# A two-batch decoder kernel: quantiser in halves, gamma and beta on two tiles at once, the last experts' sum on VectorE

### What is the reference?

```python
def fp4_quant_dequant(x):                # blocks of 16 along the row
    scale = jnp.maximum(jnp.max(jnp.abs(xb), axis=-1, keepdims=True) / 6.0, 1e-12)
    xn = xb / scale
    idx = jnp.searchsorted(_MID, jnp.abs(xn))
    return (_GRID[idx] * jnp.sign(xn) * scale).reshape(shape)
...
gate, y = fp4_linear(x, w_gate), fp4_linear(x, w_up)      # quantise x, multiply
out0 = fp4_linear(_silu(gate) * y, w_down)
...
h = x + y                                # second layer's self attention
x3 = (h - mu) * jax.lax.rsqrt(var + LN_EPS) * gamma + beta
x4 = _layernorm(x3_residual)             # x3_residual = the layer's input x + x3
...
y_all = jnp.einsum('bsd,eod->bseo', x, expert_w) + expert_b   # eight experts
out = y_all[top1] * weights              # the kernel sums all eight, seven with weight zero
```

### What does the change do?

The feed-forward's quantiser runs on tiles 0 and 1 and then on tiles 2 and 3; TensorE transposes each half into a bank of its own, ScalarE evacuates each, and the gate's matmuls of a half wait for that half. In the norm with gamma and beta, VectorE normalises tiles 0 and 1 and ScalarE tiles 2 and 3, and VectorE multiplies by gamma and adds beta over two tiles in one instruction. The sum of the last tile's experts of sequence 1 is done by VectorE at the head of norm7 instead of by GpSimd in y3. Semaphores are renamed or added (rfq_ready becomes rfq_g4_ready).

```diff
@@ -239,7 +239,8 @@
         kv1_ps, krot_ready, vblk_ready, kxT_ps, kxT_ready, kblk_ready = (
             sem("kv1_ps"), sem("krot_ready"), sem("vblk_ready"), sem("kxT_ps"), sem("kxT_ready"), sem("kblk_ready"))
         wq_ready, wT_ps, wT_ready = sem("wq_ready"), sem("wT_ps"), sem("wT_ready")
-        rfq_ps, rfq_ready, perf_ps = sems("rfq_ps"), sems("rfq_ready"), sems("perf_ps")
+        rfq_ps, rfq_g4_ready, perf_ps = sems("rfq_ps"), sems("rfq_g4_ready"), sems("perf_ps")
+        xh_ps, xh_ready = sems("xh_ps"), sems("xh_ready")
         xq_ready, gate_ps, up_ps, silu_done, h_done = sems("xq_ready"), sems("gate_ps"), sems("up_ps"), sems("silu_done"), sems("h_done")
 
         r_ready, n_ready, q_ready, fp4_ready = sems("r_ready"), sems("n_ready"), sems("q_ready"), sems("fp4_ready")
@@ -378,6 +379,8 @@
 
             def expert_sum(t):
                 def unit(b):
+                    if b == B - 1 and t == T - 1:
+                        return
                     TT, h = nc.gpsimd.tensor_tensor, t % 2
                     pool.wait_ge(ya_ready[b], (t + 1) * NE // 2)
                     TT(out=YA[b][:, h, 0:2, :], in0=YA[b][:, h, 0:2, :], in1=YA[b][:, h, 2:4, :], op=ALU.add).then_inc(yc_step[b], 1)
@@ -435,6 +438,12 @@
                 act.wait_ge(var_ready[b], 1)
                 act.wait_ge(c_in, 16)
                 rsqrt_seed(mv[b][:, 0, :, 1], C("eps"), lnv[b][:, 0, :], seed[b][:, 0, :]).then_inc(seed_ready[b], 1)
+
+            def quant_T(b):
+                act.wait_ge(xh_ps[b], 1)
+                copy(XT[2][b][:, 0:TH * P], bank(b, 0)[:, 0:TH * P]).then_inc(xh_ready[b], 1)
+                act.wait_ge(xT_ps[b], 3)
+                copy(XT[2][b][:, TH * P:], bank(b, 3)[:, 0:TH * P]).then_inc(xT_ready[b], 1)
 
             def norm0_end(b):
                 apply(b, 0, held(X[0])(b), XN)
@@ -514,7 +523,7 @@
 
             def perf_q(b):
                 act.wait_ge(rfq_ps[b], 1)
-                nc.scalar.activation(RFQ[b], bank(b, 1)[0:M, :], ACT.Exp, scale=D ** -0.5).then_inc(rfq_ready[b], 1)
+                nc.scalar.activation(RFQ[b], bank(b, 1)[0:M, :], ACT.Exp, scale=D ** -0.5).then_inc(rfq_g4_ready[b], 1)
 
             def gate(b):
                 nc.scalar.preload_act_table(ACT.Silu)
@@ -547,6 +556,13 @@
                     nc.scalar.activation(E1[b][:, t, :], bank(b, t), ACT.Exp, bias=nmx[b][:, t:t + 1],
                                          accum_out=r1[b][:, t:t + 1]).then_inc(e1_ready[b], 1)
                 return unit
+
+            def norm4_end(b):
+                act.wait_ge(norm_ready[b], 5)
+                for t in range(TH, T):
+                    nc.scalar.activation(G4[b][:, t, :], HS[1][b][:, t, :], ACT.Identity, bias=nbias[b][:, 4, t:t + 1],
+                                         scale=rstd[b][:, 4, t:t + 1]).then_inc(rfq_g4_ready[b], 1)
+                seed_of(5)(b)
 
             def x_T(b):
                 act.wait_ge(xT_ps[b], 5)
@@ -600,9 +616,9 @@
             run({"norm0": norm0, "norm0_end": norm0_end, "xn_T": xn_T, "qkv": qkv, "l2": l2, "parts0": parts(0), "parts1": parts(1), "qk_T0": qk_T(0), "qk_T1": qk_T(1), "att": att,
                  "prep_a": prep_a, "prep_b": prep_b, "prep_c0": lambda _: prep_c(0), "prep_c1": lambda _: prep_c(1),
                  "prep_d": prep_d, "out_T": out_T, "out_n": out_n, "out_p": seed_of(1), "norm1_end": applied(1, sub0, X[1]), "perf_T": turned(1),
-                 "perf_q": perf_q, "perf_o": seed_of(2), "norm2_end": applied(2, held(HS[0]), X[2]), "quant_T": turned(2), "gate": gate, "hT0": hT(0), "hT1": hT(1),
+                 "perf_q": perf_q, "perf_o": seed_of(2), "norm2_end": applied(2, held(HS[0]), X[2]), "quant_T": quant_T, "gate": gate, "hT0": hT(0), "hT1": hT(1),
                  "hT2": hT(2), "hT3": hT(3), "d3": seed_of(3), "norm3_end": applied(3, sub2, X[3]), "self_T": self_T, "self_qk": self_qk, "self_s0": self_s(0), "self_s1": self_s(1), "self_s2": self_s(2), "self_s3": self_s(3),
-                 "self_h": seed_of(4), "norm4_end": seed_of(5), "norm5_end": applied(5, held(HS[2]), X[4]), "x_T": x_T, "x_qT": x_qT, "x_s0": x_s(0), "x_s1": x_s(1), "x_pT0": x_pT(0), "x_pT1": x_pT(1),
+                 "self_h": seed_of(4), "norm4_end": norm4_end, "norm5_end": applied(5, held(HS[2]), X[4]), "x_T": x_T, "x_qT": x_qT, "x_s0": x_s(0), "x_s1": x_s(1), "x_pT0": x_pT(0), "x_pT1": x_pT(1),
                  "x_o1": x_o1, "x_oT": x_oT, "x_p": seed_of(6), "norm6_end": applied(6, sub4, X[5]), "moe_T": turned(5), "moe_l": moe_l, "y0": expert_scale(0), "y1": expert_scale(1), "y2": expert_scale(2), "y3": expert_scale(3), "norm7": seed_of(7), "norm7_end": applied(7, held(HS[3]), HS[4], (y_ready, y_ready))})
 
 
@@ -641,8 +657,9 @@
                     newton(y, v, EPS, (nt[b][:, k, 0, :], nt[b][:, k, 1, :]), rstd[b][:, k, :])
                     STT(out=nbias[b][:, k, :], in0=nt[b][:, k, 1, :], scalar=1.5, in1=nt[b][:, k, 2, :], op0=ALU.add,
                         op1=ALU.mult).then_inc(norm_ready[b], 1)
+                    if dst or k == 4:
+                        dve.wait_ge(norm_ready[b], k + 1)
                     if dst:
-                        dve.wait_ge(norm_ready[b], k + 1)
                         for t in range(TH):
                             TS(out=dst[b][:, t, :], in0=src(b)(t), scalar1=mv[b][:, k, t, 0:1], scalar2=rstd[b][:, k, t:t + 1],
                                op0=ALU.subtract, op1=ALU.mult).then_inc(ready[t // TH][b], 1)
@@ -788,9 +805,11 @@
                 norm(b, 2, lambda t: HS[0][b][:, t, :])
 
             def quant(b):
-                wait_x(dve, b, 2)
-                quantise(X[2][b][:, :, :].rearrange("p t (n k) -> p (t n) k", k=BLK),
-                         XQ[b][:, :, :].rearrange("p t (n k) -> p (t n) k", k=BLK), P, T * D // BLK).then_inc(xq_ready[b], 1)
+                for half in range(2):
+                    tt = slice(TH * half, TH * (half + 1))
+                    dve.wait_ge(x_ready[half][b], 3 * TH)
+                    quantise(X[2][b][:, tt, :].rearrange("p t (n k) -> p (t n) k", k=BLK),
+                             XQ[b][:, tt, :].rearrange("p t (n k) -> p (t n) k", k=BLK), P, TH * D // BLK).then_inc(xq_ready[b], 1)
 
             def h(t):
                 def unit(b):
@@ -845,14 +864,18 @@
 
             def norm4_end(b):
                 norm_scale(4)(b)
-                dve.wait_ge(norm_ready[b], 5)
-                dve.wait_ge(xb_ready[b], 2)
-                for t in range(T):
-                    last = STT(out=G4[b][:, t, :], in0=HS[1][b][:, t, :], scalar=mv[b][:, 4, t, 0:1], in1=WM("gamma"), op0=ALU.subtract, op1=ALU.mult)
+                for t in range(TH):
+                    last = TS(out=G4[b][:, t, :], in0=HS[1][b][:, t, :], scalar1=mv[b][:, 4, t, 0:1], scalar2=rstd[b][:, 4, t:t + 1],
+                              op0=ALU.subtract, op1=ALU.mult)
                 settle(last)
-                for t in range(T):
-                    last = STT(out=HS[2][b][:, t, :], in0=G4[b][:, t, :], scalar=rstd[b][:, 4, t:t + 1], in1=XBE[b][:, t, :], op0=ALU.mult, op1=ALU.add)
-                settle(last)
+                for half in range(2):
+                    tt = slice(TH * half, TH * (half + 1))
+                    if half:
+                        dve.wait_ge(rfq_g4_ready[b], 1 + TH)
+                    settle(TT(out=G4[b][:, tt, :], in0=G4[b][:, tt, :], in1=WM("gamma").unsqueeze(1).broadcast_to([P, TH, D]), op=ALU.mult))
+                    if half == 0:
+                        dve.wait_ge(xb_ready[b], 2)
+                    settle(TT(out=HS[2][b][:, tt, :], in0=G4[b][:, tt, :], in1=XBE[b][:, tt, :], op=ALU.add))
                 norm(b, 5, lambda t: HS[2][b][:, t, :])
 
             def x_q(b):
@@ -935,7 +958,14 @@
                 return unit
 
             def norm7(b):
-                norm(b, 7, held(HS[3])(b), lambda t: dve.wait_ge(yb_ready[b], t + 1))
+                if b == B - 1:
+                    t, h = T - 1, (T - 1) % 2
+                    dve.wait_ge(ya_ready[b], T * NE // 2)
+                    settle(TT(out=YA[b][:, h, 0:2, :], in0=YA[b][:, h, 0:2, :], in1=YA[b][:, h, 2:4, :], op=ALU.add))
+                    settle(TT(out=YA[b][:, h, 0, :], in0=YA[b][:, h, 0, :], in1=YA[b][:, h, 1, :], op=ALU.add))
+                    dve.wait_ge(y_step[b], T * NE // 2)
+                    settle(TT(out=HS[3][b][:, t, :], in0=HS[3][b][:, t, :], in1=YA[b][:, h, 0, :], op=ALU.add))
+                norm(b, 7, held(HS[3])(b), lambda t: dve.wait_ge(yb_ready[b], min(t + 1, T - 1 if b == B - 1 else T)))
 
             run({"norm0": norm0, "norm0_end": norm_scale(0, held(X[0]), XN), "l2": l2, "parts0": parts(0), "parts1": parts(1), "qk_T0": qk_T(0), "qk_T1": qk_T(1), "prep_b": prep_b,
                  "prep_w0": lambda _: prep_w(0), "prep_w1": lambda _: prep_w(1), "prep_w2": prep_w2, "prep_e": prep_e, "out_T": out_T,
@@ -1104,29 +1134,33 @@
                 mm(bank(b, 1)[0:M, :], WM("proj"), XT[1][b][:, :]).then_inc(rfq_ps[b], 1)
 
```

(24 more changed lines are left out.)

### Where does the old version spend its time?

One profiled execution on the slowest core, in us unless ns is written; L12 is line 12 of the kernel. 1 busy time (PEld: TensorE's weight loads), 2 busy tenths in 40 slices (PEclk: granted clock), 3 DMA queues, 4 the chain that ended last, 5 costly groups with the idle time before them and its releaser, 6 DMA issues.

```text
span 234.8 us, 2781 instructions
## 1 busy us (share of the span) xinstructions
PE 163.8 (70%) x813; PEld 90.5 (39%) x813; DVE 161.8 (69%) x589; ACT 107.4 (46%) x264; POOL 67.5 (29%) x117
## 2 busy tenths in 40 slices
PE   0605796898899955582597688478657768789930
PEld 0503342344333341451367345434345536534410
DVE  2677988891563257989689767898795354569873
ACT  3555667815456525172452416317254117255542
POOL 2422425411163200002557375032002000025670
PEclk9999999965699985569579659959855555999995
DMA  5940000000000000000000000000000000000003
GB/s 179 273 107 1 0 0 4 0 0 1 3 0 1 3 0 0 0 0 0 0 1 4 0 0 0 0 0 0 4 0 0 0 0 3 0 0 0 1 0 89
DMA packets 3025, 3.97 MB, mean 17 GB/s; under 512 B 169, under 2 KB 2602, under 8 KB 2883
## 3 DMA queue, kind: packets, MB, share of 16 engines
q1 hardware_dynamic: 3011, 3.80, 5.8%
HBM read 3.28 MB, written 0.52 MB: 16 GB/s over the span
## 4 chain that ended last, share of the span: by engine, by line
DVE 44%; PE 39%; ACT 9%; issue 4%; POOL 2%; DMA 1%; ACTq 0%
PE PS L952 29%; PE PS L955 8%; DVE stats L630 5%; DVE mv L633 2%; DVE odd L273 2%; DVE even L659 2%; ACT xbuf L425 2%; DVE hq L660 2%; DVE nt L623 1%; DVE ha L652 1%; DMA xbuf<-x_dram 1%; DVE even L882 1%; DVE hbuf L933 1%; DVE mxx L879 1%; ACT lnv L413 1%
## 5 line engine op out<-in xcount | busy, mean ns | idle before, releaser
L344 POOL TENSOR_SCALAR_AFFINE_SELECT PR<-PR 128x256 f32<-128x256 f32 x32 | 16.4, 517 | 36.8 <-ACT PR L483 36.5
L952 PE MATMUL PS<-PR,odd 128*32 128x512 f32 (+3 forms) x128 | 25.1, 474 | 0.8 <-POOL PR L344 0.5
L483 ACT ACTIVATE PR<-PS 128x1024 f32<-128x1024 f32 (+3 forms) x32 | 21.5, 703 | 8.1 <-PE PS L952 8.1
L952 PE MATMUL PS<-odd 64*128 64x512 bf16 (+4 forms) x80 | 20.4, 414 | 1.5 <-ACT odd L410 1.2
L955 PE MATMUL PS<-cst,even 128*90 128x128 f32 (+1 forms) x56 | 13.8, 406 | 9.7 <-ACT even L563 5.9
L413 ACT ACTIVATE lnv<-mv,cst 128x4 f32<-128x4 f32 x16 | 4.8, 297 | 32.8 <-DVE mv L633 32.8
L410 ACT ACTIVATE even<-PS 128x384 f32<-128x384 f32 (+3 forms) x22 | 11.0, 513 | 17.6 <-PE PS L955 17.6
L358 POOL TENSOR_TENSOR even<-even,hr 128x352 f32<-128x352 f32 x8 | 6.3, 787 | 35.7 <-DVE hr L654 35.7
L952 PE MATMUL PS<-wguT,xtbuf 128*128 128x352 f32 x32 | 13.9, 597 | 3.6 <-ACT xtbuf L410 3.6
L952 PE MATMUL PS<-we,xtbuf 128*128 128x512 f32 x32 | 16.4, 591 | 0.0
L383 POOL TENSOR_TENSOR odd<-odd 128x256 f32<-128x256 f32 x8 | 5.8, 726 | 32.0 <-ACT odd L410 32.0
(11 more groups left out here) (184 smaller groups left out, 389.1 us busy)
## 6 DMA issues: line engine op xcount, KB each, us to landing
wm<-wmid_dram SPq DMA_DIRECT2D x1, 1075.0 KB, 9.2
xbuf<-x_dram SPq DMA_DIRECT2D x2, 256.0 KB, 4.1
we<-wexp_dram SPq DMA_DIRECT2D x1, 512.0 KB, 11.9
out_dram<-hbuf SPq DMA_DIRECT2D x2, 256.0 KB, 2.3
wg<-wgu_dram SPq DMA_DIRECT2D x1, 352.0 KB
ebf<-ebias_dram SPq DMA_DIRECT2D x1, 260.0 KB
cst<-consts_dram SPq DMA_DIRECT2D x1, 217.5 KB, 3.1
wd<-wdn_dram SPq DMA_DIRECT2D x1, 176.0 KB, 10.0
```

The source lines that it names most:

```text
L344: nc.gpsimd.affine_select(out=p, in_=p, pattern=[[0, 2], [1, P]], compare_op=ALU.is_ge, fill=0.0, base=0, channel_multiplier=-1).then_inc( ...
L483: nc.scalar.activation(PR[:, n % SLOTS, :, 0:w], PS[:, 2 * (n % 2):2 * (n % 2) + 2, 0:w], ACT.Exp, scale=8.0).then_inc(exp_done, 1)
L952: return nc.tensor.matmul(out_, lhsT, rhs, start=start, stop=stop, skip_group_check=True)
```

### How long did it take before?

| | before |
|---|---|
| median of 3 runs | 236.64 us (236.06 to 239.05) |
| profiled execution, its own time | 236.53 us |
| its span | 234.8 us |
| TensorE matmul busy | 163.8 us (70%) |
| VectorE busy | 161.8 us (69%) |
| ScalarE busy | 107.4 us (46%) |
| GpSimd busy | 67.5 us (29%) |
| chain that ended last | DVE 44%, PE 39%, ACT 9%, issue 4%, POOL 2%, DMA 1% |
| mean granted TensorE clock | 0.801 |

### Did it help?

The kernel now needs 2.8% more time.

The changed kernel took 242.56 us (median of 4, 240.79 to 244.49) beside 236.35 us of the kernel before in the same comparison: ratio 1.0277, 95% interval 1.0202 to 1.0352, or +6.5 us (4.8 to 8.3). It is slower in both; by how much is known only to a few microseconds, and the two intervals don't overlap. Ratios leave out executions more than 1.5% above the fastest of their kernel, medians and ranges hold all, and the profiled executions of the norm alone, the halves alone, the last sum given back and the second look without the new norm are such long ones.

The account below looks back on a forecast made before the run. The prediction took VectorE as the limit in the feed-forward and summed 0.6 + 1.3 + 0.1 + 2.3 + 0.5 = 4.8 us, or 241.4 us. Less a little for slack it predicted 241.0 us, range 238.7 to 242.8.

Parts of the forecast that it names:

- main step: Gamma and beta norm of sequence 1: VectorE waits for ScalarE's two tiles, delayed by its copies of x_pT1.0; +2.3 us.
- Sequence 0's norm: Norm with gamma and beta, sequence 0: 0.6 us plus four instructions of 0.46 replace two passes of 1.15; +0.1 us.
- the quantiser's delay passed on whole: Feed-forward quantiser: nine added instructions cost 1.6 us, removed waits return 0.98 and 0.31; +0.6 and +1.3 us reach the end.
- The last experts' sum on VectorE: Kernel's end: GpSimd's sum was hidden; on VectorE it costs about 1.1 us, 0.6 comes back; +0.5 us.
- A little off for slack that the chain doesn't show: Whole kernel: the summed forecast of 241.4 us was lowered to 241.0 for slack, with no place named.

Follow-up runs that it names:

- the second look without the new norm: The changed kernel with only the gamma and beta norm put back to its old form, in more rounds: 237.65 us (median of 12), ratio 0.9971.
- first comparison: The whole change against the kernel before, four executions: 242.56 us beside 236.35 us, ratio 1.0277 (1.0202 to 1.0352).
- second comparison: The whole change again against the kernel before, on another chip, in more rounds: 240.47 us (median of 6), ratio 1.0133 (1.0082 to 1.0184).

### Why was the prediction wrong in its sum, though its main step held?

The forecast was 241.0 us, slower by just under two per cent, from a sum of 4.8 us, with a range of 238.7 to 242.8. The two comparisons gave +6.5 us (4.8 to 8.3; 236.64 times 1.0277 is 243.2, above the range) and +3.1 us (1.9 to 4.4). The direction and the wait that makes the main cost held; the sum did not, as it let every delay pass to the end at full size and put nothing on TensorE's clock.

- **The main cause: VectorE waits for ScalarE's two tiles in the norm with gamma and beta of sequence 1.** The forecast was +2.3 us, since ScalarE comes to them only after the copies of a unit that stands ahead in its list. From the first normalisation to the statistics that norm took 2.35 us before and 4.60 after, with a wait of 2.16 us in it. The norm's part alone made the kernel 1.0103 times as long (1.0038 to 1.0167), +2.4 us. With this part put back to the old form beside the whole change, the ratio fell from 1.0133 to 0.9971 (a smaller comparison had 1.0149, 1.0056 to 1.0242, for the same kernel). With VectorE doing all four tiles of sequence 1, 0.6 us more work and no wait, the stretch was 2.99 us and the kernel 1.0036 times as long. Sequence 0's norm, forecast at +0.1, went from 2.35 to 2.48 us.
- **The step that failed: the quantiser's delay passed on whole, with TensorE's stretches taken as fixed lengths.** The prediction put +0.6 and +1.3 us on the quantiser in halves and let both reach the end. The two stretches grew by 0.51 and 1.32 us, as forecast, but the kernel with the halves alone took 0.9979 times the time before (0.9944 to 1.0014): no loss. The self attention of sequence 0 behind them took 8.92 us instead of 9.86, since TensorE's granted clock was back at full (1.0, 2.4 GHz) when the score matmuls began, where before it was at half (0.50, 1.2 GHz). Later the window scores of sequence 0 took 8.05 us instead of 7.54, at a mean granted clock of 0.57 instead of 0.61. That leaves 1.4 us up to the norm of sequence 1 by the trace, where the times show none; where the rest came back, and why the clock rose earlier, is not shown.
- **This step does not explain why the first comparison came out above the range:** it makes the forecast too long, not too short. In the first profile of the changed kernel everything ahead of the first quantiser, which the change doesn't touch, took 86.71 us at a mean granted clock of 0.84, before 85.88 us at 0.92. The prediction put nothing on such stretches. In a second profile of the changed kernel it was 85.88 us again. What else made the executions of the first comparison long is open.
- **The last experts' sum on VectorE: +0.5 forecast, +0.44 measured** (from the last experts' sum to the last normalisation 5.97 us before, 6.41 after; 5.95 with that sum given back to GpSimd). GpSimd's sum was hidden. The three instructions take 1.1 us, and 0.66 comes back in VectorE's two small steps, 0.54 and 0.43 us beside GpSimd's sums and 0.15 and 0.16 without. The Trainium skill, page "SBUF — State Buffer", section "SBUF: two separate sides", says that a VectorE instruction with two SBUF inputs and a GpSimd one that reads SBUF take one port pair as an exclusive lock for a whole instruction; the trace agrees: before, the two slow steps ended at 227.21 and 227.74 us, and two of GpSimd's sums at 227.19 and 227.73.
- **"A little off for slack that the chain doesn't show".** The prediction took 0.4 us off its sum without a place for it. Behind the norm there was no slack: from there on every mark of the trace stood 4.5 us later until the last stretch. What moved the time besides was TensorE's clock in stretches that the change doesn't touch. Everything ahead of the first quantiser took 83.90 to 85.96 us in the profiles of the variants; the stretch from the window scores of sequence 1 to the first experts took 16.4 to 16.7 us in five profiled executions, 20.1 in four and 18.6 in one.

By the first profile the touched stretches give 0.51 + 1.32 - 0.94 + 0.13 + 2.25 + 0.44 = 3.7 us of the 5.0 us of span. The rest is 0.55 us in the window scores of sequence 0 and the 0.83 us ahead of the quantiser, less 0.1 in the h steps. The second profile, whose stretch ahead of the quantiser is as long as before, has 4.1 us of span, so 4.1 us is what the traces give for the change; it lies in the second comparison's interval and under the first's. Two things are open. One is whether the norm costs more than the 2.4 us of its stretches: side by side it was 3.8 (2.3 to 5.4), and by the medians of all executions 2.8 there and 4.9 with the norm alone. The other is what makes long executions so much more frequent in the variants: 4 of 8 of the norm alone and 4 of 12 of the halves alone lay over 1.5% above their kernel's fastest, but 4 of 51 of the kernel before.

### What carries over to other kernels?

Before work is split between two engines that each follow a fixed list, look at what stands ahead of the new part in the helper's list and when that ends: here 0.9 us of ScalarE's help came 2.2 us late. Where the waiting engine can do the part itself in less than the wait (0.6 us here), let it. And in a kernel in which TensorE goes between two clock levels, a delay ahead of a matmul stretch can change the stretch itself: here 1.8 us of delay went with 0.9 us less in one stretch and 0.5 us more in a later one. The sum of a trace is a forecast with that uncertainty on it.

### What did the runs show of the hardware that was not expected?

The stretch from the window scores of sequence 1 to the first experts is one program in all kernels and came out mostly at one of two lengths. Before, and then with the halves alone:

```profile
191.54:208.28 16.74, 11.57 (x79) 7.62 (x79) 10.39 (x45) 7.15 (x16) 0.00 (x0) 0.77 0.00 1
```

```profile
191.20:211.27 20.07, 15.94 (x80) 10.55 (x81) 10.57 (x45) 7.37 (x17) 0.00 (x0) 0.59 0.00 1
```

The same matmuls (79 and 80 records) took 11.57 us at a mean granted clock of 0.77 and 15.94 us at 0.59, while VectorE and ScalarE were busy about as long; the 4.4 us of TensorE time become 3.3 us of kernel. The changed kernel with the old quantiser put back had the same 20.07 us, also at 0.59. Nor is the length a property of the kernel: two profiles of the change without its norm had 16.37 us (clock 0.89) and 18.55 us (0.59). The Trainium skill, page "TensorE: Matmul & The Clock Gate", Part 1, says that activity releases the throttle and that how many matmuls run at the low clock varies from run to run of one kernel; the two profiles of one kernel agree with the latter. A few executions of such a kernel size a change of 2% badly.
